# Pairwise interactions of 32 embeddings on one core: finished rounds summed one by one early on, with unread matmuls between

### Which function is being tuned?

```python
e = stack([tbl_f[ids[:, f]] for f in range(32)])      # 1024 samples x 32 embeddings of 64
z = sum(e, axis=-1)                                    # 32 sums a sample
II, JJ = triu_indices(32, k=1)                         # 496 pairs
outer = einsum('bpd,pde,bpe->bp', e[:, II], kernels, e[:, JJ])
h = concatenate([z, outer, dense_ctx], axis=1)         # 32 + 496 + 16 columns
h = maximum(h @ W_top1 + b_top1, 0)                    # 512
h = maximum(h @ W_top2 + b_top2, 0)                    # 256
y = h @ W_top3                                         # 1
```

### Which lines change?

The rounds of a batch are now counted from the round's number (3, or the rest of the 16 when at most 4 are left). When no unit can follow and fewer than 6 rounds are in the list, one round is put in if its two units are at least one unit behind. When neither can follow, between the first and the eighth pair, up to three "fillers" are put in, one for each 0.6 us of the model's idle time less 0.6 us. A filler is one float32 matmul of the identity with 512 columns of `k_sb`, into the `t_ps` slot that the next unit will overwrite; nobody reads it. It does not move the model's clock by itself.

```diff
-    SUM_BATCHES = [4, 3, 3, 3, 3]
-    assert sum(SUM_BATCHES) == ROUNDS_A_Z
+    SUM_BATCH = 3
+    EARLY_LAG, EARLY_ROUNDS = 1, 6
...
+        WARM_MARGIN, WARM_PAIRS, FILLER, WARM_MOST = 0.6, 8, 0.6, 3
...
+        def batch():
+            left = ROUNDS_A_Z - rounds % ROUNDS_A_Z
+            return left if left <= SUM_BATCH + 1 else SUM_BATCH
...
-                if units - SUM_LAG >= A_ROUND * (rounds + SUM_BATCHES[batches % len(SUM_BATCHES)]):
-                    for _ in range(SUM_BATCHES[batches % len(SUM_BATCHES)]):
+                if units - SUM_LAG >= A_ROUND * (rounds + batch()):
+                    for _ in range(batch()):
                         plan.append(("sum", rounds))
                         rounds += 1
                         now += ROUND
-                    batches += 1
...
+            elif rounds < EARLY_ROUNDS and units - EARLY_LAG >= A_ROUND * (rounds + 1):
+                plan.append(("sum", rounds))
+                rounds += 1
+                now += ROUND
             else:
+                idle = FIRST + EVERY * (pairs + 1) - now - WARM_MARGIN
+                if 0 < pairs < WARM_PAIRS and units > 0 and idle > 0:
+                    plan += [("filler", units)] * min(WARM_MOST, int(idle / FILLER))
                 now = max(now, FIRST + EVERY * (pairs + 1))
...
+            def filler(s):
+                if s >= T_SLOTS:
+                    pe.wait_ge(s_prod, s - T_SLOTS + 1)
+                nc.tensor.matmul(t_ps[:, s % T_SLOTS, 0:HB], ident[:, :], k_sb[:, 0:HB], start=True, stop=True)
...
+                elif what == "filler":
+                    filler(n)
```

More of the change, by code:

```diff
@@ L177, in pairs_needed @@
             return s // S * NF + NF - min(a for a, _ in SUPERS[s % S])
+        WARM_MARGIN, WARM_PAIRS, FILLER, WARM_MOST = 0.6, 8, 0.6, 3
         FIRST, EVERY, UNIT, PAIR, ROUND = 6.0, 2.5 * CHUNKS, 0.95, 0.2 * CHUNKS, 1.0
         plan = []
-        now, units, rounds, pairs, others, batches, due, summed = 0.0, 0, 0, 0, 0, 0, 0, 0
+        now, units, rounds, pairs, others, due, summed = 0.0, 0, 0, 0, 0, 0, 0
+        def batch():
+            left = ROUNDS_A_Z - rounds % ROUNDS_A_Z
+            return left if left <= SUM_BATCH + 1 else SUM_BATCH
         while units < ALL_S:
```

### What does the profiler show before the change?

One profiled execution on the slowest core, in us unless ns is written; L12 is line 12 of the kernel. 1 busy time (PEld: TensorE's weight loads), 2 busy tenths in 40 slices (PEclk: granted clock), 3 DMA queues, 4 the chain that ended last, 5 costly groups with the idle time before them and its releaser, 6 DMA issues.

```text
span 478.9 us, 8131 instructions
## 1 busy us (share of the span) xinstructions
PE 443.6 (93%) x3328; PEld 255.9 (53%) x3328; DVE 322.4 (67%) x332; ACT 46.4 (10%) x104; POOL 242.3 (51%) x261
## 2 busy tenths in 40 slices
PE   0278999999999999999999999999999999999997
PEld 0154665646665556555656555665566556543432
DVE  1155888867887778787878878788768777831011
ACT  1101001110111011001111010010100000001101
POOL 6777777777777777777777777770000000000000
PEclk9998999999999999999999999999999999999999
DMA  4444453112223111111111111110000000000000
GB/s 159 115 126 146 117 156 85 27 28 51 70 49 92 29 28 27 29 26 29 27 27 29 26 29 27 27 29 2 1 0 1 1 1 1 2 0 0 1 0 0
DMA packets 12198, 19.42 MB, mean 41 GB/s; under 512 B 5089, under 2 KB 5217, under 8 KB 12162
## 3 DMA queue, kind: packets, MB, share of 16 engines
q0 software_dynamic: 8192, 8.40, 8.9%
q1 hardware_dynamic: 3682, 10.36, 6.7%
q10 hardware_dynamic: 288, 0.13, 0.2%
HBM read 18.88 MB, written 0.00 MB: 39 GB/s over the span
## 4 chain that ended last, share of the span: by engine, by line
PE 45%; POOL 39%; issue 13%; DMA 2%; DVE 0%; POOLq 0%
POOL x_nat L315 39%; PE t_ps L450 21%; PE z_ps L468 11%; PE t_ps L511 4%; PE t_ps L524 3%; PE t_ps L452 2%; PE xt_ps L511 2%; DMA x_nat<-in_tbl,ids_all 2%; PE xt_ps L430 1%; PE z_ps L511 1%; PE t_ps L504 0%; PE t_ps L535 0%; PE xt_ps L504 0%; DMA ids_all<-in_ids 0%; DVE k_sb L415 0%
## 5 line engine op out<-in xcount | busy, mean ns | idle before, releaser
L404 DVE TENSOR_TENSOR prod<-t_ps,x 128x1024 f32<-128x1024 f32 x240 | 278.6, 1215 | 73.3 <-PE t_ps L452 73.3
L315 POOL DMA_INDIRECT x_nat<-in_tbl,ids_all x256 | 241.8, 945 | 78.9 <-issue 76.8
L450 PE MATMUL t_ps<-x,k_sb 64*128 64x256 f32 x1024 | 254.7, 391 | 3.7 <-ACT x L342 1.9
L452 PE MATMUL t_ps<-x,k_sb 64*128 64x256 f32 x960 | 242.2, 394 | 0.0
L450 PEld LDWEIGHTS t_ps<-x,k_sb 64*128 64x128 f32 x1024 | 182.3, 189 | 57.7 <-issue 38.3
L452 PEld LDWEIGHTS t_ps<-x,k_sb 64*128 64x128 f32 x960 | 170.8, 189 | 0.0
L468 PE MATMUL z_ps<-prod,select 128*32 128x512 f32 x1024 | 118.2, 596 | 0.0
L468 PEld LDWEIGHTS z_ps<-prod,select 128*32 128x32 f32 x1024 | 29.2, 109 | 66.3 <-issue 45.7
L430 PE MATMUL xt_ps<-ident,x_nat 128*128 128x128 f32 x128 | 28.9, 309 | 27.3 <-DMA x_nat<-in_tbl,ids_all 23.7
L342 ACT COPY x<-xt_ps 128x256 f32<-128x256 f32 x64 | 23.8, 373 | 248.8 <-PE xt_ps L430 248.8
L430 PEld LDWEIGHTS xt_ps<-ident,x_nat 128*128 128x128 f32 x128 | 13.2, 145 | 61.9 <-DMA x_nat<-in_tbl,ids_all 31.9
(11 more groups left out here) (32 smaller groups left out, 41.8 us busy)
## 6 DMA issues: line engine op xcount, KB each, us to landing
k_sb<-in_kmat SPq DMA_DIRECT2D x16, 512.0 KB, 3.3
x_nat<-in_tbl,ids_all POOLq DMA_INDIRECT x256
w_sb<-in_w SPq DMA_DIRECT2D x4, 256.0 KB
w_sb<-in_w SPq DMA_DIRECT2D x1, 512.0 KB
w_sb<-in_w SPq DMA_DIRECT2D x2, 128.0 KB
z_sb<-in_dense_t SPq DMA_DIRECT2D x2, 64.0 KB, 4.1
ids_all<-in_ids ACTq DMA_DIRECT2D x1, 96.0 KB, 3.6
ids_all<-in_ids ACTq DMA_DIRECT2D x1, 32.0 KB, 1.7
```

What stands on the lines that cost most here:

```text
L315: nc.gpsimd.indirect_dma_start(x_nat[:, slot, c, D * r:D * r + D], None, tables[f], bass.IndirectOffsetOnAxis(ap=ids_all[:, at:at + 1], ax ...
L404: last = nc.vector.tensor_tensor(dst[:, :, at:at + n, :], src[:, :, at:at + n, :], xj, ALU.mult)
L450: nc.tensor.matmul(t_ps[:, s % T_SLOTS, j * W:j * W + W], k_sb[0:D, at], x2_of(b)[0:D, a, :], start=True, stop=True)
L452: last = nc.tensor.matmul(t_ps[:, s % T_SLOTS, HB + j * W:HB + j * W + W], k_sb[D:PART, at], second, start=True, stop=True)
```

### How long did it take before?

| | |
|---|---|
| time, median of 3 runs | 481.23 us (480.69 to 481.52) |
| profiled execution, its own time | 480.71 us |
| its span | 478.9 us |
| TensorE (PE) busy | 443.6 us, 93% |
| VectorE (DVE) busy | 322.4 us, 67% |
| GpSimd (POOL) busy | 242.3 us, 51% |
| ScalarE (ACT) busy | 46.4 us, 10% |
| mean granted TensorE clock | 0.996 |
| chain that ended last, by engine | PE 45%, POOL 39%, issue 13%, DMA 2% |

### What was expected?

Gathers were taken to bind TensorE until 42 us, with TensorE nearly full later. An earlier eighth pair (1.9 us) plus one round more (0.9 us) gave 2.8 us: 481.2 - 2.8 = 478.4 us, range 476.6 to 480.9.

### Faster or slower?

About level: a run takes 0.46% less time than it did.

| | before | changed |
|---|---|---|
| time, median of 6 runs each | 480.78 us (480.67 to 481.52) | 478.75 us (478.62 to 478.79) |
| ratio to before, 95% interval | | 0.9954 (0.9941 to 0.9967) |
| profiled execution, its span | 480.71 us, 478.9 us | 478.71 us, 476.9 us |
| TensorE busy | 443.6 us | 445.1 us (five fillers more) |
| TensorE's waits, 42.5 to 330 us: for gathers / for all else | 3.7 / 2.9 us | 0.2 / 6.9 us |

The account below looks back on a forecast made before the run.

Parts of the forecast that it names:

- Warmth gained early is given back at the next gather: Across the kernel, TensorE keeps meeting gathers, so only listed work done when they release it counts; no separate size given.
- The term for the eighth pair: At the eighth pair: it goes at about 44.4 us instead of 46.35 us, 1.9 us of work taken from the end.
- the round more behind it: Ahead of the eighth pair: five rounds done where four were before, one round more, 0.9 us.
- that sum: At the eighth pair: 1.9 us for its earlier start plus 0.9 us for one round more, 2.8 us in all.
- The list after the last gather is shorter by as much, and the gain survives: After the last gather: pairs keep their model times, so the remaining list is shorter by 2.8 us.
- The fillers' cost: In the gap before 24 us: three fillers overrun it by perhaps 2 us, which the next gaps take up.
- the prediction's own price for the low pace: Where matmuls come 0.42 us apart: a filler costs twice its 0.86 us.
- The way to a slower kernel: Early pairs: overlong fillers and rounds waiting for VectorE make the eighth pair about 2 us later than 46.35; 483.2 us; slower 0.08.

### Why was the prediction right, and the size of it too large?

It forecast 478.4 us; the measured time was 478.75 us, 2.0 us less than before where 2.8 us were forecast. That the two times lie only 0.35 us apart is in part luck: the forecast started from 481.2 us, the median of three runs of the kernel before, and the median of six is 480.78 us.

**The main cause: TensorE's idle time ahead of 44 us now holds rounds that it had to do later.** With the early rounds and without the fillers the kernel took 478.81 us against 480.91 before, which is the whole gain. With fillers alone it took 481.12 against 480.91 (ratio 1.0003, 0.9993 to 1.0013), and with the batches recounted and nothing else 480.65. Three rounds went into the gaps and two more ahead of the eighth pair, and the list from there on holds more work ahead of most pairs. Without fillers, the gain grew with the number of early rounds: 0.26 (not clear of noise), 1.06, 1.72 and 2.10 us with 0, 3, 4 and 5 of them.

**"Warmth gained early is given back at the next gather": right, though later than the next.** The fillers held the granted clock at its high level between 32 and 40 us (1.00, against 0.91 and 0.66 before) and won nothing. The early rounds without fillers held it there too, by being work. The gathers bring a pair every 5 us whatever TensorE does (the last one starts at 321.32 us before, at 321.33 us with fillers alone and at 321.24 us in the changed kernel), and it takes them in a fixed order. In the kernel with fillers alone the eighth pair was 2.88 us late and the last pair 0.38 us: the 3.7 us of waits for gathers from 42.5 to 330 us were gone, other waits rose from 2.9 to 4.5 us, and between those two pairs TensorE's idle time fell from 7.0 to 4.3 us, which made up the 2.5 us. The other way round, taking the five fillers out of the changed kernel brought the eighth pair forward from 45.77 to 44.92 us and left the last one at 325.12 instead of 324.90 us, with 1.6 us of gather waits in place of 0.2. Under "The HAM clock gate" on its page "TensorE: Matmul & The Clock Gate", the Trainium skill says that the throttled state is the default and that activity releases it. The traces agree: the first units' matmul instructions come 0.43 us apart and later ones 0.21 us, and with three fillers after the first unit the change of pace comes ahead of 26 us, in the kernels without them only between 28 and 32 us. It just isn't worth time where the gathers set the pace.

**The term for the eighth pair (1.9 us): the step that failed.** It was to go at 44.4 us, ahead of the 46.35 us of before; it went at 45.77 us, so the term, the only one of the sum that was mis-sized, came to 0.6 us. With the round more behind it (0.9 us, which held: five rounds in place of four) that makes 1.5 us. Of the 1.4 us by which the pair was late, the fillers are 0.85 us or a little more, as the kernel without them shows at 44.92 us, with gathers that stood 0.3 us later; the other 0.5 us is the rest of that sequence, which without fillers too has three units and two rounds (1.92 us in one block) after a seventh pair at 39.33 us and doesn't end by 44.4 us.

**And that sum was the wrong yardstick.** It takes TensorE's lead at the eighth pair (how much earlier it goes, plus the added work ahead of it) for the gain. With fillers alone that lead was -2.9 us and the time stayed. With only the batches recounted it was -2.0 us (46.51 us, behind a unit and a round less) and the time stayed too. Without the fillers it was 2.3 us instead of the changed kernel's 1.5 us, and the times were 478.81 and 478.75 us. What carries to the end is not where TensorE stands at one early pair but how much work the list has put ahead of the later ones. The prediction said this in its first paragraph and then summed by an early pair. With at most three and four early rounds the lead there, 1.2 and 2.0 us, happened to lie near the gains of 1.06 and 1.72 us.

**"The list after the last gather is shorter by as much, and the gain survives": right in kind, not in size.** Ahead of the last eight pairs the changed list has on average 3.4 us more work than that of before, but ahead of the very last pair about the same (190 units and 92 rounds against 189 and 93), and that pair goes 2.26 us earlier (324.90 against 327.16 us). From the eighth pair to the last the lead thus grew from 1.5 to 2.3 us. The waits for gathers fell from 3.7 to 0.2 us between 42.5 and 330 us, but those for ScalarE's copies, VectorE's products and issue rose from 2.9 to 6.9 us, so TensorE's idle time between those two pairs was the same (7.0 and 7.1 us). Its busy time there fell by 1.8 us (273.9 to 272.1 us), of which the changed list explains 0.9 us; no run shows what the other 0.9 us is. Once the list is ahead of the gathers, TensorE is no longer released by them but by its own pace and by small collisions, and more listed work seems to buy less: from 0.2 to 0.9 us of it the gain rose by 0.8 us, from 2.5 to 3.4 us of it by 0.4 us, steps that lie within the intervals of the ratios. That the new waits are the reason was read from the traces; no run took one of them away, so their part is not shown.

**The fillers' cost: right, with luck in the size.** Three fillers in the gap of the low clock were said to overrun it by 2 us; they took 4.02 us and the fourth pair came at 26.04 instead of 24.07 us. By the prediction's own price for the low pace, twice 0.86 us each, they would have taken 5.2 us and overrun the gap, 1.7 us of waiting before, by 3.5 us; the pace changed while they ran. The gaps and gather waits took that up, as was said. The way to a slower kernel, an eighth pair at about 48 us, did occur with fillers alone (49.23 us) and still cost nothing clear: even there the gathers' slack swallowed it.

### What carries over to other kernels?

Where a supply at a fixed pace releases an engine step by step in a fixed order, an early or a late start is evened out at the next waits; only work moved across a release, from behind it to ahead of it, changed the end here. So fill such gaps with work that has to be done anyway: here it paid and kept the clock up from 32 us on at the same time, and filler matmuls on top paid nothing. Measure the gain at the last release, by when it comes and by what stands ahead of it, not at an early one, and expect less than the list promises once the supply is no longer what holds the engine.

### What did the runs show of the hardware?

The column of the granted clock reads 1.00 from 20 to 28 us of the kernel before, where the matmul instructions come 0.43 us apart, twice their spacing later on (0.21 us); it reads 0.66 from 36 to 40 us, where the slow spacing is back for part of the stretch. So the low level ahead of the first rise does not appear in that column, and the spacing of like matmuls has to be read beside it. That the mean granted clock of the whole run went from 0.996 to 1.000 said nothing of the time: with fillers alone it was 1.000 too, at 481.12 us.
